# Scores of two attention stages as pairs of 64-row matmuls into two PSUM banks, with a new order of steps on every engine

## The diff under test

The scores of a tile are computed as eight matmuls with 64 rows and 128 moving columns, where there were four with 128 rows and 256 columns. Heads 0 to 7 lie in rows 0 to 63 and heads 8 to 15 in rows 64 to 127 of the array; the two halves, called `r`, write to different banks and alternate in the program. A bank now holds half of the heads for both sequences, where it held all heads of one sequence. The masks are held in both halves of the rows, so that the mask matmul is a pair of 64-row matmuls too; in the masked cross stage GpSimd copies each tile's 128 mask columns first, and the program's start writes a second copy of the mask row. `mov` has two masked copies where it had four. One semaphore tells of both banks of scores, where each bank had its own. Every engine's order of steps is new in all three stages, with some phases moved. The layout of `prob` makes the square and the subtraction of the maximum plain contiguous operations. Bias tiles of ScalarE's activations (`one`, `eps`, `magic`), here and in the other stages, become constants.

```diff
@@ -229,10 +229,14 @@
     psS = [m.bank[0], m.bank[1]]
     psT = [m.bank[2], m.bank[3]]
     psC = [m.bank[0:2], m.bank[2:4]]
+    rows = [slice(0, T), slice(T, P)]
     psQK, psXV, psO, psOY = m.bank[4], m.bank[5], m.bank[6], m.bank[7]
     psY = psOY[:, 256:384]
     tail = TailNorm(nc, m, s, w.bias_tile, psY)
     masked = not causal and w.mask_row is not None
+
+    def probs(par, r):
+        return m.prob[:, par, r, :, :, :, :].rearrange("p b i a k -> p (b i a k)")
 
 
     def on_pool(pool):
@@ -244,31 +248,32 @@
             nc.gpsimd.tensor_tensor(m.qk[:, par, :, :], m.rope[:, par, :, 0, :], m.rope[:, par, :, 1, :],
                                     ALU.add).then_inc(s["qk_sum"].sem, 1)
 
-        def mask_operand(t, par, out, which, mask, done):
+        def mask_operand(t, par, out, which, mask, n, done):
             if causal:
                 wait(pool, s["qk_ready"], t + 1)
             else:
                 wait(pool, s["qk_sum"], t + 1)
-            wait(pool, s["s_psum0"], t - 1)
-            wait(pool, s["s_psum1"], t - 1)
+            wait(pool, s["s_psum"], t - 1)
             nc.gpsimd.tensor_tensor(
                 out[:, par, :, :, :],
-                m.qk[:, par, which, :].rearrange("p (b k) -> p b k", b=SB).unsqueeze(2).broadcast_to([P, SB, 4, T]),
-                mask.unsqueeze(1).unsqueeze(3).broadcast_to([P, SB, 4, T]), ALU.mult).then_inc(s[done].sem, 1)
+                m.qk[:, par, which, :].rearrange("p (b k) -> p b k", b=SB).unsqueeze(2).broadcast_to([P, SB, n, T]),
+                mask.unsqueeze(1).unsqueeze(3).broadcast_to([P, SB, n, T]), ALU.mult).then_inc(s[done].sem, 1)
 
 
         def stationary(t, par):
-            mask_operand(t, par, m.stat, 1 if causal else 0, m.mask_ca if causal else m.mask_ac, "stat_ready")
+            mask_operand(t, par, m.stat, 1 if causal else 0, m.mask_ca if causal else m.mask_ac, 4, "stat_ready")
 
         def moving(t, par):
-            mask_operand(t, par, m.mov, 0 if causal else 1, m.mask_si if causal else m.mask_i, "mov_ready")
+            mask_operand(t, par, m.mov, 0 if causal else 1, m.mask_si if causal else m.mask_i, 2, "mov_ready")
+
+        def key_mask(t, par):
+            wait(pool, s["s_psum"], t - 1)
+            nc.gpsimd.tensor_copy(m.keys[:, par, :], w.mask_row[:, bass.ds(t * P, P)]).then_inc(s["keys_ready"].sem, 1)
 
         def square1(t, par):
             wait(pool, s["soft_done1"], t + 1)
             wait(pool, s["o_psum1"], t - 1)
-            soft = m.soft[:, 1, :].rearrange("p (c i q) -> p c i q", c=2, i=NI)
-            nc.gpsimd.tensor_tensor(m.prob[:, par, 1, :, :, :].rearrange("p i c q -> p c i q"), soft, soft,
-                                    ALU.mult).then_inc(s["prob_ready1"].sem, 1)
+            nc.gpsimd.tensor_tensor(probs(par, 1), m.soft[:, 1, :], m.soft[:, 1, :], ALU.mult).then_inc(s["prob_ready1"].sem, 1)
 
         def add_bias(t, par):
             tail.add_bias(pool, t, par)
@@ -276,11 +281,11 @@
         def slot(at, cur):
             run = Turn(at, cur)
             if causal:
-                run(square1, 2), run(add_bias, 3), run(stationary, 0), run(moving, 0)
+                run(square1, 2), run(add_bias, 3), run(moving, 0), run(stationary, 0)
+            elif masked:
+                run(rope_sum, 0), run(moving, 0), run(stationary, 0), run(key_mask, 0)
             else:
-                run(moving, 1), run(rope_sum, 0), run(stationary, 0)
-                if w.bias_tile is not None:
-                    run(add_bias, 2)
+                run(stationary, 1), run(add_bias, 3), run(rope_sum, 0), run(moving, 0)
         return slot
...
@@ -320,42 +325,42 @@
                                           w.wv[:, a * T:a * T + T], start=True, stop=True)
             mm.then_inc(s["v_psum"].sem, 1)
 
-        def scores(t, par, b):
+        def scores(t, par):
 
             wait_before(pe, before, "scores", t)
             wait(pe, s["stat_ready"], t + 1)
             wait(pe, s["mov_ready"], t + 1)
-            if causal:
-                out = psC[par][b]
-                wait(pe, s[f"soft_done{b}"], t - 1)
-                nc.tensor.matmul(out[:, :], m.ident_bf[:, :], m.causal_bf[:, :].unsqueeze(1).broadcast_to([P, 8, T]),
-                                 start=True, stop=False, skip_group_check=True)
-            else:
-                out = psS[b]
-                wait(pe, s[f"shifted{b}"], t)
             if masked:
-                nc.tensor.matmul(psS[b][:, :], m.ones_bf[:, :],
-                                 w.mask_row[:, bass.ds(t * P + b * T, T)].unsqueeze(1).broadcast_to([P, 8, T]),
-                                 start=True, stop=False, skip_group_check=True)
-            for half in range(2):
-                mm = nc.tensor.matmul(out[:, 256 * half:256 * half + 256], m.stat[:, par, b, 2 * half:2 * half + 2, :],
-                                      m.mov[:, par, b, :, :], start=not (masked or causal), stop=True,
-                                      skip_group_check=masked or causal)
-            mm.then_inc(s[f"s_psum{b}"].sem, 1)
-
-        def scores0(t, par):
-            scores(t, par, 0)
-
-        def scores1(t, par):
-            scores(t, par, 1)
-
-        def turn_probs(t, par, b):
+                wait(pe, s["keys_ready"], t + 1)
+            out = psC[par] if causal else psS
+            for r in range(2):
+                if causal:
+                    wait(pe, s[f"soft_done{r}"], t - 1)
+                else:
+                    wait(pe, s[f"shifted{r}"], t)
+            for r in range(2):
+                if causal:
+                    nc.tensor.matmul(out[r][:, :], m.pair_bf[rows[r], :], m.causal_bf[rows[r], :].unsqueeze(1).broadcast_to([T, 8, T]),
+                                     start=True, stop=False, skip_group_check=True)
+                if masked:
+                    keys = m.keys[rows[r], par, :].rearrange("p (b k) -> p b k", b=SB)
+                    nc.tensor.matmul(out[r][:, :], m.ones_bf[rows[r], :], keys.unsqueeze(2).broadcast_to([T, SB, 4, T]),
+                                     start=True, stop=False, skip_group_check=True)
+            for b in range(SB):
+                for half in range(2):
+                    for r in range(2):
+                        part = out[r][:, 256 * b:256 * b + 256].rearrange("p (i a k) -> p a i k", i=2, a=2)[:, half, :, :]
+                        mm = nc.tensor.matmul(part, m.stat[rows[r], par, b, 2 * half:2 * half + 2, :], m.mov[rows[r], par, b, :, :],
+                                              start=not (masked or causal), stop=True, skip_group_check=masked or causal)
+            mm.then_inc(s["s_psum"].sem, 1)
+
+        def turn_probs(t, par, r):
             wait_before(pe, before, "turn_probs", t)
-            wait(pe, s[f"pT_ready{b}"], t)
-            wait(pe, s[f"exp_done{b}"], t + 1)
-            for i in range(NI):
-                mm = nc.tensor.transpose(psT[b][:, i * P:(i + 1) * P], m.prob[:, par, b, i, :, :], m.ident)
-            mm.then_inc(s[f"pT_psum{b}"].sem, 1)
+            wait(pe, s[f"pT_ready{r}"], t)
+            wait(pe, s[f"exp_done{r}"], t + 1)
+            for n in range(4):
+                mm = nc.tensor.transpose(psT[r][:, n * P:(n + 1) * P], m.prob[:, par, r, n // 2, n % 2, :, :], m.ident)
+            mm.then_inc(s[f"pT_psum{r}"].sem, 1)
...
-        def outputs(t, par, b):
+        def outputs(t, par, r):
 
             wait(pe, s["o_ready"], t)
             wait(pe, s["v_ready"], t + 1)
 
-            wait(pe, s[f"prob_ready{b}" if causal else f"pT_ready{b}"], t + 1)
-            for i in range(NI):
+            wait(pe, s[f"prob_ready{r}" if causal else f"pT_ready{r}"], t + 1)
+            for n in range(4):
+                b, i = n // 2, 2 * r + n % 2
                 at = 18 * (NI * b + i)
                 for c in range(2):
 
-                    lhsT = m.prob[:, par, b, i, c, :] if causal else m.probT[:, b, i, c * T:c * T + T]
+                    lhsT = m.prob[:, par, r, b, n % 2, c, :] if causal else m.probT[:, r, n, c * T:c * T + T]
                     mm = nc.tensor.matmul(psO[c * T:c * T + T, at:at + 18], lhsT, m.vals[:, par, b, i, :, c, :], start=True, stop=True)
-            mm.then_inc(s[f"o_psum{b}"].sem, 1)
+            mm.then_inc(s[f"o_psum{r}"].sem, 1)
...
@@ -399,12 +405,14 @@
         def slot(at, cur):
             run = Turn(at, cur)
             if causal:
-                run(values, 1), run(project_outputs, 4), run(scores1, 1), run(turn, 0), run(outputs1, 2)
-                run(project, 0), run(scores0, 1), run(turn_outputs, 3), run(outputs0, 2)
+                run(scores, 1), run(turn, 0), run(turn_outputs, 3), run(project, 0), run(outputs1, 2)
+                run(project_outputs, 3), run(outputs0, 2), run(values, 0)
+            elif masked:
+                run(turn_probs0, 2), run(turn, 0), run(project_outputs, 4), run(project, 0), run(scores, 1)
```

(140 more changed lines are left out.)

24 lines of the change are left out of this document (10 added, 14 removed).

## What the kernel has to compute

```python
def _L0_attn_ref(x, w_qkv, w_proj, b_proj):              # 16 heads of 8, causal
    scores = jnp.einsum('bhqd,bhkd->bhqk', q, k) * hs ** (-0.5)
    p = jax.nn.softplus(scores)
    p = p * p
    p = p * causal
    attn = p / (jnp.sum(p, axis=-1, keepdims=True) + 1e-09)
    out = jnp.einsum('bhqk,bhkd->bhqd', attn, v)
...
def _L0_xattn_ref(q_x, kv_x, mask, Wq, Wkv, Wout):        # 16 heads of 8, rotary q and k
    dots = jnp.einsum('bhqd,bhkd->bhqk', q, k) * SCALE
    dots = jnp.where(mask[:, None, None, :], dots, neg)
    attn = jax.nn.softmax(dots, axis=-1)
    out = jnp.einsum('bhqk,bhkd->bhqd', attn, v)
...
# _L1_xattn_ref: as _L0_xattn_ref with biases on q, k, v and the output, and no mask
x = _layernorm(x + _L0_attn_ref(x, ...))
x = _layernorm(x + _L0_xattn_ref(x, ctx_1024, mask_BxS2_bf1, ...))
x = _layernorm(x + _L0_ffn_ref(x, ...))
x = _layernorm(x + _L1_attn_ref(x, ...))
x = _layernorm(x + _L1_xattn_ref(x, ctx_1024, ctx_1024, ...))
x = _layernorm(x + _L1_ffn_ref(x, ...))
```

## Baseline

| | |
|---|---|
| time, median of 3 runs (range) | 650.99 us (650.51 to 651.1) |
| profiled execution: its time, its span | 650.72 us, 648.9 us |
| busy over the span | PE 82%, PEld 66%, DVE 67%, ACT 52%, POOL 35% |
| causal stage, 30 to 100 us: PE, DVE, ACT, POOL busy of 70.00 us | 66.89, 53.53, 60.92, 44.03 |
| masked cross stage, 120 to 185 us: the same of 65.00 us | 65.00, 48.64, 37.39, 28.35 |
| biased cross stage, 440 to 500 us: the same of 60.00 us | 59.96, 49.36, 34.98, 31.20 |

### One profiled run, no edit

One profiled execution on the slowest core, in us unless ns is written; L12 is line 12 of the kernel. 1 busy time (PEld: TensorE's weight loads), 2 busy tenths in 40 slices (PEclk: granted clock), 3 DMA queues, 4 the chain that ended last, 5 costly groups with the idle time before them and its releaser, 6 DMA issues. The chain is left out here.

```text
span 648.9 us, 16195 instructions
## 1 busy us (share of the span) xinstructions
PE 531.8 (82%) x5518; PEld 427.3 (66%) x5525; DVE 437.4 (67%) x1090; ACT 336.7 (52%) x808; POOL 226.7 (35%) x254
## 2 busy tenths in 40 slices
PE   3999997999999685999699999969999986920035
PEld 2777776888887553677588888858888864300025
DVE  2677784777777479445545555557888864689985
ACT  2888882555555431233244554525556554773333
POOL 2666653453533123565400000025545520033500
PEclk9999995999999699999989999979999996965558
DMA  4620000100000000000000000000000000000002
GB/s 128 200 74 12 12 9 12 27 20 23 20 16 2 2 0 2 1 1 1 4 15 11 13 12 17 1 13 26 23 20 24 12 2 1 1 1 0 0 0 65
DMA packets 17853, 13.30 MB, mean 20 GB/s; under 512 B 1617, under 2 KB 17041, under 8 KB 17810
## 3 DMA queue, kind: packets, MB, share of 16 engines
q1 hardware_dynamic: 17810, 12.74, 6.6%
HBM read 8.01 MB, written 1.05 MB: 14 GB/s over the span
## 5 line engine op out<-in xcount | busy, mean ns | idle before, releaser
L341 PE MATMUL bank<-a_mov,a_stat 128*128 128x256 f32 x256 | 67.1, 385 | 0.0
L1197 POOL TENSOR_TENSOR e_hid<-e_gated,e_relu 128x512 f32<-128x512 f32 x32 | 40.6, 1267 | 51.5 <-DVE e_gated L1312 51.3
L520 DVE TENSOR_REDUCE rowmax<-bank 128x8 f32<-128x512 f32 x64 | 44.0, 687 | 15.3 <-PE bank L341 15.3
L341 PEld LDWEIGHTS bank<-a_mov,a_stat 128*128 128x128 f32 x256 | 50.1, 196 | 5.8
L1073 PEld LDWEIGHTS bank<-body_sb,e_hid 128*128 128x128 f32 x288 | 37.5, 195 | 21.4 <-issue 13.0
L139 POOL TENSOR_TENSOR xb<-X,made_bias 128x128 f32<-128x128 f32 x32 | 14.5, 454 | 100.1 <-DVE r L149 89.3
L1174 ACT ACTIVATE e_relu<-bank 128x512 f32<-128x512 f32 x36 | 21.5, 597 | 53.2 <-PE bank L1051 44.1
L434 ACT ACTIVATE vals<-bank 64x128 f32<-64x128 f32 x96 | 26.3, 274 | 40.9 <-PE bank L377 25.5
L254 POOL TENSOR_TENSOR a_stat<-qk,head_sb 128x512 f32<-128x512 f32 x32 | 33.3, 1040 | 38.8 <-ACT qk L424 37.5
L1312 DVE TENSOR_TENSOR e_gated<-e_relu,bank 128x512 f32<-128x512 f32 x32 | 22.0, 686 | 31.0 <-PE bank L1061 21.4
L1380 PE MATMUL bank<-head_sb,q_col 128*128 128x128 f32 x10 | 3.3, 421 | 48.0 <-DVE q_col L1477 48.0
(11 more groups left out here) (254 smaller groups left out, 1492.6 us busy)
## 6 DMA issues: line engine op xcount, KB each, us to landing
xs<-X SPq DMA_DIRECT2D x56, 64.0 KB, 1.8
body_sb<-in_body SPq DMA_DIRECT2D x3, 954.0 KB, 5.1
kvT<-in_ctxT SPq DMA_DIRECT2D x32, 64.0 KB, 1.9
out<-X SPq DMA_DIRECT2D x4, 256.0 KB, 2.3
body_sb<-in_body SPq DMA_DIRECT2D x1, 953.5 KB, 5.1
X<-in_x SPq DMA_DIRECT2D x1, 896.0 KB, 6.5
mid_sb<-in_mid SPq DMA_DIRECT2D x1, 448.0 KB, 3.3
head_sb<-in_head SPq DMA_DIRECT2D x1, 424.0 KB, 4.1
```

The costliest lines, as they stand in the source:

```text
L341: mm = nc.tensor.matmul(out[:, 256 * half:256 * half + 256], m.stat[:, par, b, 2 * half:2 * half + 2, :], m.mov[:, par, b, :, :], start=no ...
L520: nc.vector.tensor_reduce(m.rowmax[:, b, :], psS[b][:, :].rearrange("p (x k) -> p x k", k=T), AX.X, ALU.max).then_inc(s[f"max_done{b}"].se ...
L1197: nc.gpsimd.tensor_tensor(m.hid[:, n % DEEP, :], a, m.relu[:, n % DEEP, :], ALU.mult).then_inc(s["hid_ready"], 1)
```

## Timing with the edit

Run time went down by 0.8%.

The changed kernel takes 645.23 us (median of 8 runs) against 651.05 us before, a ratio of 0.992 with a 95% interval of 0.990 to 0.994. That is faster, but by 5.8 us where 30 were forecast, and outside the range of 606 to 638 us. The profiled execution has a span of 644.0 us, 4.9 us less than before.

A forecast was written before the change was run, and what follows sets the result against it. The prediction took TensorE to bound both cross stages, with ScalarE close behind it in the causal stage. It summed -15 (masked), -11 (biased), -7 (causal) and +2 (start) to -31 us and predicted 621 us, range 606 to 638.

The forecast's parts named there:

- The pairs run at once: Score matmuls: row pairs overlap as column pairs do, so scores fall by 0.85 us a tile, a mask pair another 0.2.
- The slot gives up what TensorE gives up: Cross stages, limited by TensorE: masked slot loses 1.05 us, biased 0.85 us a tile; 15 and 11 us booked.
- VectorE as the next limit: Biased cross stage: losing 0.85 us a tile brings it near VectorE's 82%, so 11 us were booked.
- The causal stage, 7 us: Causal stage: may shorten by ScalarE's idle time of 13%, some 0.6 us a tile; 7 us booked.
- The start, 2 us: Program start: the second mask conversion, behind a later load, and its companion cost about 2 us.
- The constants: Constant biases of ScalarE's activations: nothing was booked for them.

## Looking back

### Why the prediction was wrong

**The pairs run at once: right.** The prediction carried the overlap of matmuls in different columns over to different rows. The sixteen score records take 1.07 us in the change, with two records started every 0.11 us, where eight of twice the columns took about 1.7 us of steps. What TensorE's columns need in a slot fell by 1.00, 1.02 and 0.81 us in the causal, masked and biased stage, as forecast (1.05 and 0.85). The Trainium skill, "TensorEngine Tiling (Array Packing)", Key Properties, says that different tiles can load weights and multiply in parallel; the trace agrees. Its section on PSUM Pressure says that different row tiles write to different banks; the change does so, and no run here tries one bank.

**The slot gives up what TensorE gives up: wrong, and the main cause of the miss.** This step booked 15 us for the masked and 11 us for the biased cross stage, because TensorE was busy for all of both. The steady slots fell by only 0.28 us (6.38 to 6.10) and 0.13 us (6.10 to 5.97); from the first tile to the last the masked stage took 93.2 us after 93.5, the biased one 91.5 after 89.6. TensorE's waits and gaps grew by 0.74 and 0.68 us a slot. The new order puts the projection right behind the transpose of x, with one short step between, so that TensorE stands while ScalarE copies the transpose; before, two steps covered the copy. With this one wait taken away (the projection read the transpose of the tile before) and the changed kernel left as it was otherwise, the slots fell to 5.65 and 5.55 us and the kernel from 645.2 to 629.1 us, into the forecast range. So the wait makes up some 0.4 us of the 0.7 us; the other 0.3 us are small gaps between steps that no run isolated. The prediction read the new order from the diff and did not walk it through: TensorE, transpose, who copies it, what TensorE has to do meanwhile.

**VectorE as the next limit: it did not come to bear.** The prediction booked less for the biased stage because VectorE was busy for 82% of it. Cutting 0.4 us of VectorE's maxima from every cross slot moved no slot by more than 0.06 us, whether for the bank whose result the next step waits for (646.8 us) or for the other (644.8 us, against 645.2).

**The causal stage, 7 us: half right.** The slot fell by 0.37 us, not 0.6, and the stage from its first tile to its last by 2.9 us. The prediction put the limit at ScalarE; in the trace after, TensorE waits longest there for GpSimd's stationary copies (0.51 us ahead of the mask matmul). No run tested what taking that wait away would give.

**A term that was missing: the clock.** TensorE's granted clock stood at 1.2 GHz from 96 to 120 us and from 428 to 445 us, where the kernel before had it from 99 to 112 and from 430 to 440 us. Tiles 0 to 5 took 2.7 and 3.3 us longer in the two cross stages. Thirty-eight extra matmuls of no use, most of them put where TensorE was idle, brought the full clock back sooner, made these tiles 3.3 and 5.1 us shorter, and with them the kernel took 640.25 us against the change's 645.23. Taking away the wait for the transposed x had the same effect without extra work: the low stretches there lasted 14 and 10 us and not 24 and 17 us. So part of the clock's cost comes from the same wait. The Trainium skill, "TensorE: Matmul & The Clock Gate", What's actually happening, says that the default state is throttled and activity releases it. The runs agree in direction: with less idle time the clock rose sooner. But the profile's busy time alone does not tell it: with the score records in the order of their halves, TensorE was busy for 80.00 of 80.00 us of the causal stage and stayed at the lower clock.

**The start, 2 us: nearly right.** The first transpose came 1.4 us later. The step of the program ahead of it ended with ScalarE's copies at 6.2 us before; now VectorE ends it at 7.6 us, after two mask conversions (2.45 us together, behind the later load) and the operand of the paired mask matmul.

**Where the 5.8 us come from.** What the steady slots gave, the start and the first slots took back. The gain that is left comes behind them: from the last tile's transpose of the biased stage to the end it is 4.9 us. Of these, 1.8 us are the drain of the biased stage, which no run took apart, and 3.0 us the quantised part (109.9 us before, 106.9 after). The constants, taken as nothing in the prediction, are some of it: alone in the kernel before they made the quantised part 1.1 us shorter and the kernel 1.6 us faster, with an interval that includes no change. The other 1.9 us go with the clock, by the traces and not by a run made for it, and are luck as far as the prediction goes. From 3 us after the start of the quantised part, the traces of the kernel before and of the change read:

```profile
542.00:551.00 9.00, 6.68 (x23) 3.91 (x22) 3.80 (x11) 5.58 (x10) 0.00 (x0) 0.79 0.00 1
540.00:549.00 9.00, 6.77 (x27) 3.95 (x26) 5.10 (x13) 6.33 (x12) 0.00 (x0) 0.99 0.00 1
```

The kernel before fell back to 1.2 GHz from 545.8 to 549.2 us, and the change did not. The same code of the quantised part took 106.6 to 106.9 us in the three traces without that second fall (among them the change), and 108.3 to 109.6 us in the five with it; the kernel with fewer maxima of bank 0 has it, the one with fewer maxima of bank 1 has not.

Not tried: the pairs in the old order of steps, and one semaphore for each bank in the new one. So how much of the waits the new order was bound to bring is open.

### What to carry to other kernels

A TensorE busy of 100% holds the latency of its matmuls: before booking a saving there in full, add up the starts of its records against their columns and see what waits come up. When a diff reorders steps, walk the new order once for each handover (produce, copy on another engine, consume) and ask what the consumer does meanwhile. Work taken from TensorE, and waits added to it, can cost clock in stages that fill slowly; look at the granted clock of the first slots. Before a small gain is credited to a change, compare the granted clock of the parts that it did not touch.

### What the runs showed of the hardware

- A constant in place of a 128x1 bias tile makes an activation some 0.09 us shorter: with the constants alone in the kernel before, the logarithm of 128x512 in the causal stage fell from 0.722 to 0.631 us, and the norm's of 128x1 from 0.289 to 0.197 us. The Trainium skill, "ScalarE: Activation LUTs", What ACT_TABLE_LOAD costs, gives about 93 ns for each pointer operand; the trace agrees.

The logarithm before and with the constants alone, the columns being busy time and mean of one:

```profile
L456 ACT ACTIVATE a_soft<-a_soft,one 128x512 f32<-128x512 f32 x32 | 23.1, 722 | 0.9
L456 ACT ACTIVATE a_soft<-a_soft 128x512 f32<-128x512 f32 x32 | 20.2, 631 | 0.9
```

- Matmuls in different row halves overlapped even where the program lists one half after the other: in one such step three of eight records of the second half started within 0.006 us of records of the first. In the order of pairs all eight did, in the masked stage 0.003 us apart.
- At the lower clock the sixteen paired score records took 2.08 us, at the full one 1.07 to 1.16 us; listed by halves, 2.93 and 1.60 us.
